# Scores on 32-row tiles in halves of heads, relative scores moved in halves, exponential behind the transposition, experts with tokens on partitions

**Trace summary.** The page is one execution under the profiler, slowest core; times in us unless marked ns, Lnnn a source line. Parts: engine busy times, 40 slices in busy tenths (PEclk is TensorE's granted clock), DMA queues, the critical chain, the costliest instruction groups (busy, mean ns, idle before and its releaser), DMA issues.

```text
span 119.3 us, 2514 instructions; the slowest of 8 cores (114.5 to 119.3 us)
## 1 busy us (share of the span) xinstructions
PE 77.5 (65%) x810; PEld 49.9 (42%) x810; DVE 60.6 (51%) x185; ACT 40.1 (34%) x90; POOL 31.8 (27%) x64
## 2 busy tenths in 40 slices
PE   3848999950000990299041009897999997799982
PEld 1217454530000440145010009754656786679861
DVE  4686489700002700440071037759899886773561
ACT  0443881350000221044104003444687767430200
POOL 3184606940000420060006006335220212431000
PEclk9999999995555559558985555899999999975699
DMA  1794059341111511111111100000000000000001
GB/s 40 202 257 136 4 176 146 33 158 47 51 52 52 206 52 54 51 62 52 54 52 52 52 19 5 0 5 0 0 8 0 5 0 5 0 3 0 22 27 44
DMA packets 4056, 6.52 MB, mean 55 GB/s; under 512 B 308, under 2 KB 2612, under 8 KB 4044
## 3 DMA queue, kind: packets, MB, share of 16 engines
q1 hardware_dynamic: 3356, 5.95, 16.8%
q10 hardware_dynamic: 688, 0.41, 1.4%
HBM read 4.00 MB, written 2.36 MB: 53 GB/s over the span
## 4 chain that ended last, share of the span: by engine, by line
DMA 51%; PE 35%; issue 4%; DVE 3%; ACT 3%; ACTq 1%; POOL 1%; DVEq 0%; SPq 0%; POOLq 0%
DMA relsh<-rel_scratch 29%; DMA rel_scratch<-relst 16%; PE ps L1091 6%; DMA cx<-ctx 6%; PE ps L1176 5%; PE ps L1099 4%; PE ps L1147 4%; PE ps L1114 3%; PE ps L1076 2%; PE ps L1067 2%; PE ps L1129 2%; PE ps L1060 1%; PE ps L1166 1%; PE ps L1123 1%; PE ps L1139 1%
## 5 line engine op out<-in xcount | busy, mean ns | idle before, releaser
L1091 PE MATMUL ps<-Ky,Qx 128*128 128x512 f32 x32 | 21.6, 784 | 23.5 <-DVE SS L721 23.4
L721 DVE TENSOR_TENSOR SS<-ps,relsh 128x512 f32<-128x512 f32 x8 | 5.4, 687 | 38.7 <-DMA relsh<-rel_scratch 38.7
L542 ACT ACTIVATE P<-SS 128x512 f32<-128x512 f32 x16 | 9.9, 629 | 30.3 <-POOL SS L420 29.0
L420 POOL TENSOR_TENSOR SS<-SS,negm 128x512 f32<-128x512 f32 x8 | 8.3, 1041 | 41.2 <-DVE negm L732 41.2
L1091 PEld LDWEIGHTS ps<-Ky,Qx 128*128 128x128 f32 x32 | 6.4, 232 | 28.0 <-issue 27.9
L1099 PE MATMUL ps<-tab,P 128*128 128x128 f32 x64 | 10.9, 311 | 0.0
L1099 PEld LDWEIGHTS ps<-tab,P 128*128 128x128 f32 x64 | 8.9, 166 | 4.2 <-issue 3.9
L547 ACT COPY PT<-ps 128x512 f32<-128x512 f32 x12 | 6.8, 585 | 6.3 <-PE ps L1099 6.1
L1076 PE MATMUL ps<-relw,Qx 128*128 128x512 f32 x16 | 8.8, 660 | 0.0
L394 POOL TENSOR_SCALAR veps<-mv 128x1 f32<-128x1 f32 x12 | 2.6, 219 | 22.7 <-DVE mv L683 22.7
L1123 PE MATMUL ps<-tab,on 128*128 128x128 f32 x8 | 2.4, 305 | 8.6 <-DVE on L754 8.5
(11 more groups left out here) (83 smaller groups left out, 136.3 us busy)
## 6 DMA issues: line engine op xcount, KB each, us to landing
rel_scratch<-relst SPq DMA_DIRECT2D x4, 512.5 KB, 9.6
relsh<-rel_scratch SPq DMA_DIRECT2D x4, 512.0 KB
wall<-W SPq DMA_DIRECT2D x2, 256.0 KB, 6.9
w<-W SPq DMA_DIRECT2D x2, 256.0 KB, 7.2
cx<-ctx ACTq DMA_DIRECT2D x2, 128.0 KB, 5.3
X<-x SPq DMA_DIRECT2D x2, 128.0 KB, 5.1
out<-yst SPq DMA_DIRECT2D x4, 64.0 KB, 1.5
tab<-table ACTq DMA_DIRECT2D x1, 143.0 KB, 3.7
```

The costliest lines, as they stand in the source:

```text
L420: g.tensor_tensor(SS[:, b, :, :], SS[:, b, :, :], negm[:, b, :].unsqueeze(2).broadcast_to([128, NY, S]), ALU.add).then_inc(subtracted_by_p ...
L542: A.activation(P[:, b, :], SS[:, b, :, :].rearrange("p y j -> p (y j)"), ACT.Exp, scale=HD ** -0.5 if a == ATT else 1.0).then_inc(exponent ...
L1091: m.matmul(ring("scores", a, b), Qx[:, b // 2, b % 2, :], Ky[a][:, :, b * S:(b + 1) * S], start=True, stop=True).then_inc(scores_done, 1)
```

**Starting point.**

| | before |
|---|---|
| time, median of 3 | 122.56 us (122.43 to 123.82) |
| the profiled execution's span, slowest core | 119.3 us |
| spans of the 8 cores | 114.5 to 119.3 us |
| busy TensorE, VectorE, ScalarE, GpSimd | 77.5, 60.6, 40.1, 31.8 us |
| mean granted TensorE clock | 0.814 |
| DMA moved, mean rate over the span | 6.52 MB, 55 GB/s |

**Reference program.**

```python
# x, ctx: (64, 64, 128); f32 throughout
def attn(x):                                   # x is layernormed
    q, k, v = heads(x @ Wq + bq), heads(x @ Wk + bk), heads(x @ Wv + bv)
    scores = einsum('bhid,bhjd->bhij', q, k)
    rel = einsum('bhid,pd->bhip', q, rel_key)
    bias = take_along_axis(rel, clip(j - i + p - 1, 0, p - 1), axis=3)
    attn = softmax(where(j <= i, (scores + bias) * hd ** -0.5, -inf))
    return merge(attn @ v) @ Wo + bo
def xattn(x, c):                               # no mask, no scale
    return merge(softmax(heads(x @ Wq.T + bq) @ heads(c @ Wk.T + bk)) @ heads(c @ Wv.T + bv)) @ Wo.T + bo
def ffn(x):
    top_gates, top_idx = top_k(x @ Wg.T + bg, 2)
    h = gelu(einsum('nd,erd->enr', x, W1))     # 8 experts, rank 64
    eout = 2 * einsum('enr,edr->ned', h, W2)
    return sum(softmax(top_gates) * eout[top_idx])
x = x + attn(layernorm(x)); x = x + xattn(layernorm(x), ctx); x = x + ffn(layernorm(x))
```

**Patch.**

- Scores and relative scores: the queries stay as they come (Q), and each product uses 32 rows (4 heads) of queries and 4 masked copies of the keys (Km). A unit is computed in two halves of 8 heads. A half of the relative scores is two products of 32 rows, 128 queries and 256 columns; a half of the scores is four of 32 rows, 64 queries and 256 columns, two for each sequence, in two PSUM banks.
- The relative scores of a half (8 heads) are written to scratch and read back by themselves: 8 writes, and 16 reads of 64 partitions each, instead of 4 and 4.
- The shifted scores are transposed first, and the exponential reads the transposed PSUM bank and writes PT; the copy behind the transposition is gone.
- The experts' hidden values have tokens on partitions: one product of 512 columns, GELU with the deviation as its scale, the gate as a broadcast factor, and four transpositions a unit before the down product. The product that spread the gates, its split into three bf16 parts and the selection table are gone. The third layernorm is folded in: W1 and Wg are centred once by a product with (I - 1/128), and the tokens go to TensorE without normalisation.
- The bank of every PSUM use and the engine of many copies come from tables, and the order of work of all engines and of the loads is new. The key copies of the first attention are all on ScalarE, most value copies and some others on VectorE. Weights and biases are loaded in other pieces; two activations on a spare tile load ScalarE's function tables ahead of their use. Ten products of zeros stand first on TensorE instead of eight in two places.

```diff
...
-            def write_relative(u):
-
-                sp.wait_ge(relative_masked, batch(ATT, 2 * u + 1))
-                sp.wait_ge(constants_made, 5)
-                sp.dma_start(bass.AP(relD, u * 128 * (SC + 1), [[SC + 1, 128], [1, SC + 1]]),
-                             relst[:, u, :]).then_inc(relative_written[u], 16)
-
-            def read_relative(u):
-
-                sp.wait_ge(relative_written[u], 16)
-                sp.dma_start(relsh[:, u, :, :].rearrange("p b c -> p (b c)"),
-                             bass.AP(relD, u * 128 * (SC + 1) + S - 1, [[S * (SC + 1), NX], [SC, S], [1, SC]])
-                             ).then_inc(relative_read[u], 16)
...
+            def write_relative(u, h):
+
+                sp.wait_ge(relative_masked, 2 * u + h + 1)
+                sp.wait_ge(constants_made, 4)
+                sp.dma_start(bass.AP(relD, (u * 2 + h) * 128 * ROW, [[ROW, 128], [1, ROW]]),
+                             relst[:, u, h, :]).then_inc(relative_written[u][h], 16)
+
+            def read_relative(u, h):
+
+                sp.wait_ge(relative_written[u][h], 16)
+                for par in range(2):
+                    sp.dma_start(relsh[64 * par:64 * par + 64, u, h, :],
+                                 bass.AP(relD, ((u * 2 + h) * 128 + 64 * par) * ROW + S - 1, [[ROW - 1, S], [1, HALF]])
+                                 ).then_inc(relative_read[u][h], 16)
...
-            write_relative(0)
-            write_relative(1)
-            read_relative(0)
-            write_relative(2)
-            read_relative(1)
-            write_relative(3)
-            read_relative(2)
-            read_relative(3)
+            write_relative(0, 0)
+            write_relative(0, 1)
+            write_relative(1, 0)
+            write_relative(1, 1)
+            read_relative(0, 0)
+            read_relative(0, 1)
+            write_relative(2, 0)
+            read_relative(1, 0)
+            read_relative(1, 1)
+            write_relative(2, 1)
+            write_relative(3, 0)
+            read_relative(2, 0)
+            write_relative(3, 1)
+            read_relative(2, 1)
+            read_relative(3, 0)
+            read_relative(3, 1)
...
+            def weight(u, h):
+
+                once(gelu_done, u + 1)
+                once(mixed, u + 1)
+                g.tensor_tensor(hw[:, u, h * 256:(h + 1) * 256].rearrange("p (e r) -> p e r", r=R),
+                                hg[:, u, h * 256:(h + 1) * 256].rearrange("p (e r) -> p e r", r=R),
+                                coef[:, u, 4 * h:4 * h + 4].unsqueeze(2).broadcast_to([128, 4, R]),
+                                ALU.mult).then_inc(by_engine["weight",]["pool"], 1)
...
-            def probs_T(a, b):
-                act.wait_ge(probs_transposed, batch(a, b))
-                A.copy(PT[:, b, :], ps[:, 4 + b % 2, :]).then_inc(probs_moved_by_act, 1)
...
+            def exponentials(a, u, h):
+                act.wait_ge(scores_transposed[a], 2 * u + h + 1)
+                A.activation(PT[a][:, u, h, :], whole("scores_T", a, u, h),
+                             ACT.Exp, scale=HD ** -0.5 if a == ATT else 1.0).then_inc(exponentials_done[a], 1)
...
+            def add_relative(u, h):
+                dve.wait_ge(scores_done[ATT], 2 * u + h + 1)
+                dve.wait_ge(relative_read[u][h], 32)
+                v.tensor_tensor(SS[ATT][:, u, h, :].rearrange("p (c k) -> p c k", c=2), pair("scores", ATT, u, h),
+                                relsh[:, u, h, :].rearrange("p (c k) -> p c k", c=2),
+                                ALU.add).then_inc(relative_added, 1)
...
+            def scale_logits(u):
+                once(row_landed, 16)
+                once(deviation_done[FFN], u + 1)
+                dve.wait_ge(logits_done, u + 1)
+                v.scalar_tensor_tensor(lg[:, u, :], ps[:, bank("logits", u), 0:E], rstd[:, u:u + 1], bgrep,
+                                       ALU.mult, ALU.add).then_inc(logits_scaled, 1)
...
-            def second_part(u):
-                dve.wait_ge(first_part_done, u + 1)
-                for to in (coefr[:, u, :], coefp[:, u, 1, :]):
-                    last = v.tensor_tensor(to, coef[:, u, :], coefp[:, u, 0, :], ALU.subtract)
-                last.then_inc(second_part_done, 1)
-
-            def third_part(u):
-                dve.wait_ge(second_part_done, u + 1)
-                v.tensor_tensor(coefp[:, u, 2, :], coefr[:, u, :], coefp[:, u, 1, :],
-                                ALU.subtract).then_inc(parts_done, 1)
+                v.scalar_tensor_tensor(coef[:, u, :], eq[:, u, 1, :], egate[:, u:u + 1], eq[:, u, 0, :],
+                                       ALU.mult, ALU.add).then_inc(mixed, 1)
...
-                once(gate_rows_done, u + 1)
-                cols = slice(h * 256, (h + 1) * 256)
-                v.tensor_tensor(hw[:, u, cols], ring("gate_rows", u)[:, cols], hg[:, u, cols],
-                                ALU.mult).then_inc(hidden_weighted, 1)
+                once(mixed, u + 1)
+                v.tensor_tensor(hw[:, u, h * 256:(h + 1) * 256].rearrange("p (e r) -> p e r", r=R),
+                                hg[:, u, h * 256:(h + 1) * 256].rearrange("p (e r) -> p e r", r=R),
+                                coef[:, u, 4 * h:4 * h + 4].unsqueeze(2).broadcast_to([128, 4, R]),
+                                ALU.mult).then_inc(by_engine["weight",]["dve"], 1)
+
+            def hidden_T(u, h):
+                once(hidden_transposed, 2 * u + h + 1)
+                v.tensor_copy(hwT[:, u, h * 256:(h + 1) * 256],
+                              ps[:, bank("hidden_T", u, h), 0:256]).then_inc(by_engine["hidden_T",]["dve"], 1)
...
+            def take(banks, *by):
+
+                for b in banks:
+                    for s, n in emptied.get(b, ()):
+                        once(s, n)
+                    emptied[b] = by
+
+            def warm(b, n):
+
+                take([b])
+                once(constants_made, 2)
+                for k in range(n):
+                    m.matmul(ps[:, b, :], zeros[:, 0:128], zeros[:, :], start=True, stop=True)
...
+            def centred():
+                take([bank("centred")], (centred_moved, 1))
+                once(centre_made, 1)
+                once(up_weights_landed, 16)
+                m.matmul(whole("centred"), centre[:, :], w1[:, :], start=True, stop=True).then_inc(centred_done, 1)
...
-            def relative(b):
-                take(ring_bank("relative", b), (relative_masked, batch(ATT, b)))
-                stay_busy(ring_bank("relative", b), "relative", b)
...
+            def relative(u, h):
+                b = bank("relative", u, h)
+                take([b, b + 1], (relative_masked, 2 * u + h + 1))
                 once(relative_keys_made, 1)
-                once(lower_moved, unit(ATT, b // 2))
-                once(*upper_queries(ATT, b // 2))
-                m.matmul(ring("relative", b), Qx[:, b // 2, b % 2, :], relw[:, :, :], start=True,
-                         stop=True).then_inc(relative_done, 1)
-
-            def scores(a, b):
+                once(*at(("queries", ATT), u))
+                for r in (2 * h, 2 * h + 1):
+                    last = m.matmul(ps[:, b + r % 2, 0:NK * S], Q[32 * r:32 * r + 32, tokens(u)],
+                                    relw[32 * r:32 * r + 32, :, :], start=True, stop=True)
+                last.then_inc(relative_done, 1)
+
+            def scores(a, u, h):
+                b = bank("scores", a, u, h)
                 if a == ATT:
-                    take(ring_bank("scores", a, b), (relative_added, b + 1))
+                    take([b, b + 1], (relative_added, 2 * u + h + 1))
+                    for k in range(NK):
+                        once(*at(("keys",), NK * (u // 2) + k))
                 else:
-                    take(ring_bank("scores", a, b), subtracted(a, b))
-                stay_busy(ring_bank("scores", a, b), "scores", a, b)
-                if a == ATT:
-                    once(keys_spread[b // (BC // 2)], NY)
-                else:
-                    once(cross_keys_spread, NY)
-                once(lower_moved, unit(a, b // 2))
-                once(*upper_queries(a, b // 2))
-                m.matmul(ring("scores", a, b), Qx[:, b // 2, b % 2, :], Ky[a][:, :, b * S:(b + 1) * S],
-                         start=True, stop=True).then_inc(scores_done, 1)
-
...
-            def probs_T(a, b):
-                take(4 + b % 2, moved(a, b))
-                stay_busy(4 + b % 2, "probs_T", a, b)
-                pe.wait_ge(exponentials_done, batch(a, b))
-                for k in range(NY // 2):
-                    last = m.transpose(ps[:, 4 + b % 2, k * 128:(k + 1) * 128], P[:, b, k * 128:(k + 1) * 128], ident)
-                last.then_inc(probs_transposed, 1)
...
+            def scores_T(a, u, h):
+                b = bank("scores_T", a, u, h)
+                take([b], (exponentials_done[a], 2 * u + h + 1))
```

(178 more changed lines are left out.)

1095 lines of the change are left out of this document (523 added, 572 removed).

**Estimate beforehand.** The prediction took the relative scores' round trip through DRAM as the bound. It summed 24 + 49 + 12 + 3 = 88 us, gave back a few for exponential and order, added about one for the experts: 86 us, between 79 and 97.

**Effect.** Run time went down by 27.8%.

The kernel after the change takes 88.3 us (median, 87.84 to 89.48) against 122.5 us: the ratio is 0.7216, with a 95% interval of 0.7164 to 0.7269. The forecast was 86 us, between 79 and 97. The ratios leave out executions in which the cores of one die ran longer at a lower granted clock, and each is to the kernel before as it ran beside that variant, so they differ a little from the quotient of the medians.

What follows compares the result with a forecast made beforehand.

Steps and rivals of the forecast that it cites:

- The reads and writes need some 21 us, from about 13 us on, under compute: Relative scores' DRAM round trip: 2 MB read and 2 MB written at about 200 GB/s, in halves, some 21 us.
- The first addition runs near 24 us: First addition of relative scores, held by the first read until 38 us before, was to run near 24 us.
- 49 us behind the last read and 12 us for the other additions and what follows them: Work behind the last read, 48.8 us; the first attention's other additions, maxima, transpositions and copies, some 12 us.
- 3.3 us from span to time: Allowance added to get from the profiled span to the measured time: 3.3 us.
- the 2 us net: From 88 to 86 us: exponential without copy and denser order give back a few, expert transpositions take about one.
- Scoring is dearer in columns, but the small tiles should overlap: Score products: 2048 columns a unit instead of 1024, 14 us more TensorE if unoverlapped; small tiles expected to overlap.
- Without overlap: Score products: if the small tiles do not overlap, the time would be near 96 us.
- The experts' four more transpositions take about a microsecond: Experts: four more transpositions a unit were to take about one microsecond.
- The counter case: reads stay on two engines, 125 us: Relative-score reads stay on two engines, twice as many, plus serial score tiles: about 125 us; slower given 0.02.

**Why the prediction was right.**

The main cause of the gain is the access pattern of the read of the shifted relative scores. In the kernel before its outermost dimension has two entries, and the read ran at 51 GB/s on an eighth of the DMA's capacity (busy share 0.13 of 16 engines); for 9.9 us of the first one no compute engine had any work, and VectorE waited 38.7 us for the four. With the read cut by partitions, so that 64 rows stand outermost, and nothing else changed, the kernel before fell to 0.768 of its time (95.8 us); the whole change gives 0.7216. With the read put back into its old form in the kernel after, the time rose from 88.3 to 105.4 us and the rate fell to 53 GB/s. Cutting the read into two DMAs by columns, which leaves two entries outermost, gave 1.007. So it is the shape of the read, not the number of DMAs and not the halves. That it is the two entries of the outermost dimension, and not the 128 partitions or the third dimension that the slow patterns also have, rests on the busy share alone, two of 16 engines.

The Trainium skill, page "DMA: Bandwidth & Descriptors", section "Why a DMA increments its semaphore by 16 and not by 1", says that the number of engines is the largest one up to 16 that divides the slowest dimension, larger than 1, of both patterns. By that rule, 2 entries outermost give 2 engines and 64 rows give 16. The traces agree: 0.13 of 16 is two, and the new kernel reaches a share of 0.90 at 225 GB/s. No run gave the read another outermost length than 2 or 64.

Point by point:

- "The reads and writes need some 21 us, from about 13 us on, under compute": held but for 4 us. Writes start at 14.0 us, the last reads are issued by 37 us, the traffic ends near 39 us, and no addition waits for a read.
- "The first addition runs near 24 us": 3 us too early. It ran at 27.3 us, and not for the DMA: the read had been issued at 16.6 us and such reads land in 3.4 us. VectorE works in its fixed order, and value copies, key copies and two mask additions of the relative scores stand ahead of the first addition; it ran right behind the mask at 26.70 us. The term was taken from when the data arrive, where the order of the engine that uses them ended last.
- "49 us behind the last read and 12 us for the other additions and what follows them, so 61 us behind the first addition": the sum holds, 59.5 us (27.3 to 86.8), its two parts do not. The additions take 22.0 us from first to last (27.3 to 49.3), not 12, and 37.5 us lie behind the last one, where the old kernel had 47.4 us (71.9 to 119.3). The new order moves work from behind the additions to between them: the first residual of the self attention starts at 39.4 us, ahead of the last addition, and in the old kernel at 74.7 us, behind it. With only the read changed in the old kernel the 48.8 us behind the last read did stay. That the sum came out is in part luck, as it knew neither of the half clock from 27 to 54 us nor of the cheaper scoring, which pull in opposite ways.
- "3.3 us from span to time": 1.5 us here (86.8 and 88.3). With the 2 us net that the forecast took off for the exponential, the denser order and the experts it was 24 + 59 + 3 = 86; measured are 27.3 + 59.5 + 1.5 = 88.3. The late first addition adds 3.3 us, the rest adds 0.5 and takes 1.5, so the forecast is 2.3 us low.
- "Scoring is dearer in columns, but the small tiles should overlap": the overlap is right, and stronger than said, so that scoring is not dearer. Eight products of 32 rows, 64 queries and 256 columns take 1.10 us at the full clock. One after another they would take 3.4 us by an estimate that gives each half of the 0.86 us of a 512-column product, so about 3.1 pass at a time, and a unit's scores cost 1.10 us instead of 1.72. (Without overlap the forecast named 96 us; its own 86 and 14 us make 100.) The Trainium skill, page "TensorE: Matmul & The Clock Gate", section "Part 3: Packing small matmuls — row/col tiling", gives a speedup of 3.07 for four tiles on different rows; the trace agrees with that size, though here each half's four tiles lie on two groups of 32 rows and two column halves.
- "The experts' four more transpositions take about a microsecond": too simple. The end from the last residual on takes 11.4 us on every core of the new kernel. In the old one it takes 16.3 us on five cores and 13.3 us on three. The difference of 3 us within the old kernel is the clock alone: from 103.0 to 114.5 us it is 0.70 on the five cores and 1.00 on the three. So against a core with the full clock the new end saves 2 us; the rest is that TensorE keeps its clock there (1.00 from 75.5 to 85 us on all eight cores). The form is no gain by itself: added to the old kernel with fast reads it raised the ratio from 0.768 to 0.8196.
- "The counter case: reads stay on two engines, 125 us": it did not come about, and its price was too high. With the reads on two engines the changed kernel takes 105.4 us, as the small score tiles still overlap, and as the halves and the order hide part of even slow reads: the first maxima of the cross attention run at 62.5 us, before the last read is back at 66.4 us.

What each part is worth depends on which is changed first. With slow reads everything but the read is worth 0.145 (1 to 0.8555), with fast ones 0.046 (0.768 to 0.7216, some 5.7 us of the old time); the read is worth 0.232 in the old kernel and 0.134 in the new one (0.8555 to 0.7216). The two parts of the gain are not additive: part of what the halves and the order hide is no longer there once the reads are fast. Which share of the 0.046 belongs to the smaller score products, to the exponential behind the transposition, to the halves or to the order was not separated.

**What to carry to other kernels.**

Where a DMA is on the chain, look at its rate and at its share of the 16 engines before anything else: 51 GB/s at 0.13 with nothing else running is a pattern on two engines, and one more way of cutting it can be worth more than all reordering (28 us of 34 when it is changed first, 17 us when it is changed last). A forecast of a pipeline that has lost its wait should be a sum of where each engine's fixed order puts the work, not of when the data land. A new form of a stage is to be moved together with its order: the experts' form alone cost 6 us in the old one.

**What the runs showed of the hardware that was not expected.**

On the slowest core (core 1) of the new kernel the granted clock was 0.52 from 27 to 54 us with TensorE busy in 24.2 of those 27 us, and 1.00 before and 0.98 after. All eight cores have 0.50 to 0.56 in that stretch; the other seven also have a low clock in part of the first 27 us (0.78 to 0.81 in the mean). Ahead of the fall TensorE of core 1 had been busy 0.70 us of 2.55. Being busy again did not bring the full clock (2.4 GHz) back for some 26 us:

```profile
24.85:27.40 2.55, 0.70 (x4) 0.33 (x4) 2.55 (x6) 0.00 (x0) 0.74 (x1) 1.00 0.28 106
27.50:29.20 1.70, 1.68 (x8) 0.85 (x8) 1.60 (x3) 0.00 (x0) 0.29 (x1) 0.60 1.00 189
29.30:53.00 23.70, 21.46 (x297) 12.96 (x296) 14.23 (x34) 4.55 (x8) 9.91 (x13) 0.50 0.36 88
```

With ten products of zeros put into the gap the clock from 27 to 40 us rose to between 0.63 and 1.00, depending on the core, and fell again afterwards (0.50 to 0.64 from 40 to 54 us). A busy TensorE was no safeguard there either: on core 0 of that kernel the clock was 0.60 from 12 to 25 us, ahead of the first of these products at 26.2 us, with TensorE busy in 12.9 of 13 us.

```profile
12.00:25.00 13.00, 12.90 (x69) 8.67 (x68) 5.79 (x14) 6.79 (x16) 1.69 (x4) 0.60 0.45 126
```

What makes the clock fall is open. The half clock has a price: on the two cores whose clock rose from 0.50 to 1.00 the span fell by 2.5 and 3.1 us (to 83.3 and 82.7), though the slowest core gained nothing and the time stayed at 88.55 us. The price is also seen in the old kernel, whose end took 16.3 us on one core and 13.3 us on another (core 0 and core 1, the last residual to the end):

```profile
103.00:119.30 16.30, 12.87 (x78) 10.64 (x77) 8.70 (x47) 2.79 (x9) 1.88 (x4) 0.79 0.06 18
```
```profile
104.70:118.00 13.30, 9.81 (x78) 8.14 (x77) 8.56 (x47) 2.75 (x9) 1.88 (x4) 1.00 0.07 22
```

The same 78 instructions of TensorE take 12.9 us at 0.79 and 9.8 us at 1.00, while VectorE's time hardly moves (8.7 and 8.6 us): all 3 us are TensorE's.
